# An epsilon add and one elementwise product moved to VectorE, constants folded later, loads and queues reordered

## What was changed

The epsilon add of the last graph's last layer norm goes from GpSimd to VectorE, and so does the product of nearness and adjacency for the first graph only. The VectorE function that made `1 + eps` and folded the batch-norm constants is cut in two: `shift_eps` stays at the front, `fold_norms` comes after the first split of x2T; `scaled_ident` waits for the first part alone. The loads are reordered, and the queues of the four compute engines too; 27 warm-up matmuls become 24.

```diff
@@ loads
             load_consts(D, START["ident"], "w0_het")
+            load_adjT(0)
             load_consts(START["ident"], LAYER_START, "front_const")
-            load_adjT(0)
+            load_adj(1)
             load_xT(1)
-            load_adj(1)
-            load_xT(2)
-            load_xT(3)
             load_x(0)
             load_adj(2)
+            load_xT(2)
+            load_adjT(1)
+            load_consts(LAYER_START, SPLIT_START, "layer_const")
+            load_split(0)
             load_x(1)
-            load_adjT(1)
+            load_adjT(2)
+            load_xT(3)
             load_adj(3)
-            load_consts(LAYER_START, SPLIT_START, "layer_const")
-            load_adjT(2)
-            load_split(0)
+            load_conv2()
             load_split(1)
-            load_conv2()
             load_split(2)
             load_x(2)
+            load_adjT(3)
             load_x(3)
-            load_adjT(3)
@@ GpSimd
-                pool.wait_ge(ready["setup_dve"], 1)
+                pool.wait_ge(ready["one_eps"], 1)
...
             def last_layer_norm(t):
 
-                pool.wait_ge(moments_ready[3], T * LAST + t + 1)
-                pool.tensor_scalar(var_eps[3][:, t:t + 1], moments[3][:, t, 1:2], EPS, None, ALU.add).then_inc(var_eps_ready[3], 1)
                 pool.wait_ge(var_eps_ready[3], BATCH + t)
...
             setup()
             degree_norm(0)
-            batch_norm_roots()
             scaled_ident()
+            self_loops(0)
             degree_norm(1)
-            self_loops(0)
             layer_norm(0, 0)
             degree_norm(2)
             self_loops(1)
-            self_loops(2)
             residual_bias(0)
+            batch_norm_roots()
             layer_norm(0, 1)
+            layer_norm(1, 0)
+            masks(0)
             degree_norm(3)
-            layer_norm(1, 0)
-            residual_bias(1)
             split_conv2(0)
             split_conv2(1)
             split_conv2(2)
             split_conv2(3)
-            masks(0)
+            residual_bias(1)
             residual_conv(0)
             layer_norm(1, 1)
-            near_edges(0)
...
@@ VectorE
+            def near_edges(n):
+
+                dve.wait_ge(ready["near"], n + 1)
+                dve.wait_ge(loaded["adjT"][n], 16)
+                wait(dve, "nmp_p", n)
+                dve.tensor_tensor(nearT[:], near[:], adjT_in[:, n].rearrange("p t n -> p (t n)"), ALU.mult).then_inc(ready["nearT"], 1)
...
+            def shift_eps():
+                dve.wait_ge(ready["front_const"], 16)
+                dve.tensor_scalar(one_eps[:], const("eps"), 1.0, None, ALU.add).then_inc(ready["one_eps"], 1)
+
             def fold_norms():
                 dve.wait_ge(ready["front_const"], 16)
-                free(dve.tensor_scalar(one_eps[:], const("eps"), 1.0, None, ALU.add))
...
                 dve.bn_aggr(moments[3][:, t], stats[3][:, t]).then_inc(moments_ready[3], 1)
+                dve.wait_ge(moments_ready[3], T * LAST + t + 1)
+                dve.tensor_scalar(var_eps[3][:, t:t + 1], moments[3][:, t, 1:2], EPS, None, ALU.add).then_inc(var_eps_ready[3], 1)
...
             split_rows()
-            fold_norms()
+            shift_eps()
             front_mix(0)
...
+            split_weights(0)
             gin_out(0)
-            split_weights(0)
+            setup_edges()
             gin_norm(0)
-            setup_edges()
             front_norm(1)
-            split_weights(1)
             split_x2T(0)
+            fold_norms()
             embeddings(0)
             split_c1(0)
             split_factors(0)
             gin_out(1)
-            front_mix(2)
+            split_weights(1)
+            near_edges(0)
+            gin_norm(1)
             conv_residual(0)
-            gin_norm(1)
+            split_weights(2)
...
@@ TensorE
-            warm(13)
+            warm(11)
             warm(1)
             warm(1)
             project_hom(0)
-            warm(1)
-            warm(1)
             project_het(0)
             front_aggregate(0)
-            project_het(1)
-            project_hom(1)
             warm(1)
             warm(1)
             warm(1)
             warm(1)
+            project_het(1)
+            project_hom(1)
+            warm(1)
             project_het(2)
-            warm(1)
             front_aggregate(1)
             gin_aggregate(0)
...
-            reset_x(0)
             near_sum(0)
-            state_x(0)
             turn_x2(1)
+            state_x(0)
+            reset_x(0)
             gates_conv(0)
...
```

More of the change, by code:

```diff
@@ L222, in gnn_stack_kernel @@
         products = """
-            w0_hom w0_het front_const layer_const conv2_loaded w_hi w_lo conv2_hi conv2_lo setup_dve setup_chain minus_half minus_we minus_ident bn_var bn_rstd stored
+            w0_hom w0_het front_const layer_const conv2_loaded w_hi w_lo conv2_hi conv2_lo setup_dve one_eps setup_chain minus_half minus_we minus_ident bn_var bn_rstd stored
             rows row_hi row_pair idle eps_ident adj_diag deg deg_eps norm hom_p het_p hom_in het gate_tanh agg0 hom_het gated mixed mixed_exp relu_part
@@ L435, in _ @@
             split_conv2(3)
-            masks(0)
+            residual_bias(1)
             residual_conv(0)
             layer_norm(1, 1)
-            near_edges(0)
+            residual_conv(1)
             layer_norm(2, 0)
-            residual_conv(1)
+            self_loops(2)
+            near_edges(1)
             layer_norm(0, 2)
+            residual_bias(2)
             masks(1)
-            near_edges(1)
-            residual_bias(2)
             layer_norm(1, 2)
+            layer_norm(2, 1)
             self_loops(3)
-            layer_norm(2, 1)
             residual_conv(2)
             layer_norm(0, 3)
-            masks(2)
             residual_bias(3)
             near_edges(2)
+            layer_norm(1, 3)
+            layer_norm(2, 2)
+            layer_norm(3, 0)
+            masks(2)
+            residual_conv(3)
+            masks(3)
+            near_edges(3)
             edge_bias(2, 6)
             edge_bias(2, 7)
[L456 to L461, removed]
             edge_bias(3, 0)
@@ L667, in _ @@
             degree(1)
-            front_het(1)
             front_exp(0)
-            front_hom(1)
             degree(2)
             front_gate(1)
+            front_hom(1)
+            front_het(1)
             front_gate(2)
             keep_hT(0)
+            split_weights(0)
             front_exp(1)
@@ L678, in _ @@
             degree(3)
-            split_weights(0)
-            front_het(2)
-            split_weights(1)
-            front_het(3)
-            front_hom(3)
             keep_x2T(0)
@@ L686, in _ @@
             split_conv2(1)
-            messages(0)
             split_conv2(2)
+            front_hom(3)
             keep_hT(1)
@@ L692, in _ @@
             hidden(1)
+            front_gate(3)
             squares(0)
+            messages(0)
             round_factors(0)
+            split_weights(1)
             split_weights(2)
             nearness(0)
+            front_het(2)
             conv_out(0)
             round_nmpT(0)
-            front_exp(2)
             keep_x2T(1)
             reset_gate(0)
+            front_exp(2)
+            update_gate(0)
             candidate(0)
-            update_gate(0)
             conv1_out(1)
-            front_gate(3)
             squares(1)
@@ L708, in _ @@
             keep_x3T(0)
-            messages(1)
             nearness(1)
+            front_het(3)
             round_keys(0)
@@ L715, in _ @@
             keep_values(0)
+            messages(1)
             exponentials(0, 0)
@@ L719, in _ @@
             seed(0, 3)
+            round_nmpT(1)
             hidden(2)
-            round_nmpT(1)
             exponentials(0, 1)
@@ L727, in _ @@
             exponentials(0, 2)
-            exponentials(0, 3)
+            front_exp(3)
             keep_turned(0, 1)
@@ L732, in _ @@
             seed(0, 7)
+            keep_x2T(2)
             update_gate(1)
-            keep_x2T(2)
             candidate(1)
-            front_exp(3)
+            exponentials(0, 3)
+            conv1_out(2)
             keep_turned(0, 2)
-            conv1_out(2)
             exponentials(0, 4)
             exponentials(0, 5)
+            squares(2)
+            messages(2)
+            round_factors(2)
+            keep_x3T(1)
+            keep_turned(0, 4)
             exponentials(0, 6)
-            squares(2)
-            keep_turned(0, 4)
-            keep_x3T(1)
+            seed(1, 0)
             exponentials(0, 7)
             keep_turned(0, 5)
-            messages(2)
-            round_factors(2)
             round_keys(1)
             round_queries(1)
-            seed(1, 0)
             keep_turned(0, 6)
@@ L755, in _ @@
             seed(1, 2)
+            exponentials(1, 0)
+            keep_values(1)
+            conv_out(2)
             seed(1, 3)
-            conv_out(2)
-            keep_values(1)
```

(135 more changed lines are left out.)

## The program it belongs to

```python
x = _layernorm(x + L0(x, adj))   # gated mix of a normalised aggregate and a linear part, elu
x = _layernorm(x + L1(x, adj))   # GIN: ((1 + eps) * x + adj @ x) @ W1 + b1, relu, @ W2 + b2
x = _layernorm(x + L2(x, adj))   # below
x = _layernorm(x + L3(x, adj, adj))   # attention, 8 heads, edge bias and mask from adj
# in L2:
    h = _bn(_conv1d(xc, conv1_w, 0), bn1_g, bn1_b, bn1_m, bn1_v)
    h = jax.nn.relu(h)
    h = _bn(_conv1d(h, conv2_w, 8), bn2_g, bn2_b, bn2_m, bn2_v)
    x_conv = jnp.transpose(jax.nn.relu(h + xc), (0, 2, 1))
    A = jnp.exp(-dist) * mask          # nearness times adjacency
    x_nmp = jnp.einsum('bnm,bmd->bnd', A, msg)
    # a GRU cell takes x_conv, x_nmp and x
```

## Where the time went without the edit

| | |
|---|---|
| time, median of 3 | 146.62 us (146.48 to 146.64) |
| profiled execution, its own time | 146.82 us |
| its span, slowest core | 144.9 us |
| spans of the 8 cores | 143.9 to 144.9 us |
| TensorE busy | 133.8 us, 92% |
| VectorE busy | 100.3 us, 69% |
| ScalarE busy | 98.2 us, 68% |
| GpSimd busy | 69.2 us, 48% |

### Its profile

One profiled execution on the slowest core, in us unless ns is written; L12 is line 12 of the kernel. 1 busy time (PEld: TensorE's weight loads), 2 busy tenths in 40 slices (PEclk: granted clock), 3 DMA queues, 4 the chain that ended last, 5 costly groups with the idle time before them and its releaser, 6 DMA issues.

```text
span 144.9 us, 3281 instructions; the slowest of 8 cores (143.9 to 144.9 us)
## 1 busy us (share of the span) xinstructions
PE 133.8 (92%) x1102; PEld 112.9 (78%) x1102; DVE 100.3 (69%) x365; ACT 98.2 (68%) x229; POOL 69.2 (48%) x100
## 2 busy tenths in 40 slices
PE   6999788999899999999999999999999999899960
PEld 2475666899899987998997789999959987689530
DVE  6147567429579878989869188797785886397462
ACT  3448286992456668999996999997938755636520
POOL 2346785999304092130385902015760039998213
PEclk9999999999999999999999999999999999999998
DMA  4889997000000000000000000000010000000111
GB/s 109 160 232 274 328 297 264 14 0 0 7 0 0 0 0 5 0 0 2 5 0 0 7 0 0 0 5 2 0 36 5 0 0 0 0 5 2 41 36 36
DMA packets 4196, 6.78 MB, mean 47 GB/s; under 512 B 466, under 2 KB 2516, under 8 KB 4052
## 3 DMA queue, kind: packets, MB, share of 16 engines
q1 hardware_dynamic: 4180, 6.57, 15.5%
HBM read 6.05 MB, written 0.52 MB: 45 GB/s over the span
## 4 chain that ended last, share of the span: by engine, by line
PE 60%; POOL 11%; ACT 6%; DVE 6%; DMA 6%; issue 5%; SPq 4%; POOLq 0%; DVEq 0%; ACTq 0%
PE layer_bank_b L1382 11%; PE turn_bank L1522 8%; DMA adjT_in<-in_adjT 6%; PE att_bank L1549 5%; PE score_bank L1498 5%; POOL conv_lo L354 3%; SPq L251 3%; PE layer_bank_a L1413 3%; POOL mask L374 3%; PE node_bank L1337 2%; PE turn_bank L1528 2%; POOL nearT L391 2%; PE node_bank L1270 2%; PE node_bank L1344 1%; PE turn_bank L1312 1%
## 5 line engine op out<-in xcount | busy, mean ns | idle before, releaser
L319 POOL TENSOR_SCALAR var_eps<-moments 128x2 f32<-128x2 f32 x15 | 4.0, 270 | 51.3 <-DVE moments L897 51.0
L1058 DVE CUSTOM_DVE_ANT_0 weights<-score_bank,mask 128x256 f32<-128x256 f32 x44 | 16.2, 420 | 5.8 <-issue 4.1
L622 ACT ACTIVATE score_bank<-adj_in,minus_we 128x512 f32<-128x512 f32 x22 | 14.9, 692 | 4.3 <-DVE lowest L1058 4.3
L1522 PE MATMUL turn_bank<-consts,weights 128*128 128x128 f32 x112 | 17.1, 275 | 0.6 <-DVE lowest L1058 0.4
L630 ACT ACTIVATE weights<-weights,lowest 128x256 f32<-128x256 f32 x32 | 14.0, 508 | 0.9 <-DVE lowest L1058 0.9
L1522 PEld LDWEIGHTS turn_bank<-consts,weights 128*128 128x128 f32 x112 | 12.5, 140 | 2.1 <-issue 1.5
L366 POOL TENSOR_TENSOR edge<-edge,mask 128x512 f32<-128x512 f32 x10 | 11.7, 1168 | 0.8
L321 POOL TENSOR_TENSOR rstd<-var_eps,minus_half 128x2 f32<-128x2 f32 x15 | 11.0, 736 | 1.3
L639 ACT ACTIVATE weightsT<-turn_bank 128x512 f32<-128x512 f32 x12 | 7.2, 598 | 6.4 <-PE turn_bank L1528 6.2
L1382 PE MATMUL layer_bank_b<-c_lo,conv_hi 128*128 128x256 f32 x68 | 9.6, 288 | 0.0
L1277 PE MATMUL layer_bank_c<-idle 128*128 128x512 bf16 x27 | 8.3, 438 | 1.3 <-POOL idle L324 1.3
(11 more groups left out here) (266 smaller groups left out, 411.2 us busy)
## 6 DMA issues: line engine op xcount, KB each, us to landing
weightsT<-in_conv SPq DMA_DIRECT2D x1, 1088.0 KB, 12.7
adj_in<-in_adj SPq DMA_DIRECT2D x4, 256.0 KB, 6.6
adjT_in<-in_adjT SPq DMA_DIRECT2D x4, 256.0 KB, 8.5
xT_in<-in_xT SPq DMA_DIRECT2D x4, 128.0 KB, 5.7
x_in<-in_x SPq DMA_DIRECT2D x4, 128.0 KB, 9.7
consts<-in_packed SPq DMA_DIRECT2D x1, 512.0 KB, 8.7
consts<-in_packed SPq DMA_DIRECT2D x1, 384.0 KB, 10.1
out<-result SPq DMA_DIRECT2D x3, 128.0 KB, 1.7
```

What stands on the lines that cost most here:

```text
L622: act.activation(score_bank(a, h)[:], adj_in[:, a].rearrange("p t m -> p (t m)"), ACT.Copy, scale=minus_we[:, h:h + 1]).then_inc(ready["se ...
L1058: dve.tensor_tensor_reduce(out=weights[:, h % GH, cols], in0=score_bank(a, h)[:, cols], in1=bias[:, cols], scale=1.0, scalar=HUGE, op0=ALU ...
L1522: last = pe.matmul(turn_bank(a, h)[:, k * N + t * P:k * N + (t + 1) * P], weights[:, h % GH, t * N + k * P:t * N + (k + 1) * P], const("id ...
```

## A guess before measuring

TensorE was taken as nearly always busy from about 39 us to the tail, so the dense stretch's start, its holes and the tail decide: 0.8 + 0.2 + 0.3 = 1.3 us off 146.62 us gives 145.3 us, range 144.2 to 146.4 us.

## On the chip

Slower: a run takes 0.62% more time than it did.

The changed kernel is slower: 147.55 us median (4 runs), against 146.55 us for the kernel before beside it. The ratio is 1.0062, with a 95% interval of 1.0046 to 1.0079. One of the four runs, 163.01 us, had one die at clocks of 0.82 to 0.85 and is left out of the ratio. The profiled execution took 147.47 us by its own time, with a span of 145.7 us on the slowest core. The changed kernel has 25 warm-up matmuls, not 24 as was said ahead of the prediction: two fewer than the 27 before.

The account below looks back on a forecast made before the run.

Parts of the forecast that it names:

- all reordering of the queues: Engine queues: the remaining reordering, together with three fewer warm-up matmuls, was taken as neutral.
- the 0.8 us that it took for the front: Before the dense stretch: sooner transposed adjacency (0.9 us less transfer) and first graph's front bring about 0.8 us there.
- strongest way to slower: Dense stretch: in-order queues stall, multiply holding VectorE, first mask GpSimd before the fourth degree norm; costs about 2 us, 147.3 us.
- 0.5 us expected: First graph's front: about 0.5 us sooner, as VectorE no longer waits for batch-norm folding ahead of the first mix.
- The nearness product on VectorE: Nearness times adjacency: about 0.65 us on VectorE against 1.41 us on GpSimd; removes TensorE's 0.4 us hole, half counted.
- The tail: End of kernel: second epsilon add, 0.20 us on GpSimd between two roots, leaves the serial chain; 0.3 us with hand-over.

## Afterwards

### Why the prediction was wrong

The prediction said 145.3 us, with at most 146.4 us, and 0.79 for faster; the change measured 147.55 us against 146.55 us. Two of its steps failed: the one that set all reordering of the queues down as neutral, and the 0.8 us that it took for the front. The two placements behind them are about equally dear: putting back either one alone brings the time to that of the kernel before or below it.

**The main cause of the slowdown is the new order on GpSimd late in the kernel.** The masks of graphs 2 and 3, 1.95 and 1.92 us, now run from 98.65 to 103.17 us with one short operation between them, right ahead of graph 3's product of nearness and adjacency; before, the mask of graph 2 ran ahead of graph 2's product and that of graph 3 behind the product. Nearness was ready at 101.91 us, the product began at 103.14 us, and TensorE idled 0.65 us. With GpSimd's late order alone put back the kernel took 146.72 us beside 146.76 us for the kernel before: the loss was gone. The stretch from graph 3's convolution to the sum that uses the product shrank by 0.82 us, the largest single loss against the kernel before. The prediction had named a mask that holds GpSimd as its strongest way to slower, but meant the first mask, in the front; the one that cost was 75 us later, in a part of the diff that its sum leaves out. That the 147.3 us given for that case lie close to the 147.55 us measured is luck.

**The front's gain was there and was lost again.** The prediction took 0.8 us from the sooner transposed adjacency, and expected that at the dense stretch. The steps up to there held: the first graph's mix started 0.59 us sooner (0.5 us expected), the second front aggregate 0.81 us (medians of the cores), and the transpose of x2 1.24 us. But graph 0's second convolution began at 28.95 us against 28.91 us. The sum counted the folding of the batch-norm constants as taken out of VectorE's way and did not ask where it went. It went directly ahead of the activation that needs it, at 25 to 28 us, under GpSimd's subtractions, where two one-column operations took 1.23 and 1.12 us instead of 0.16 us. With the folding alone moved into VectorE's wait for GpSimd's root, at about 21.5 us, the convolution started 1.14 us sooner relative to the front and the kernel took 146.34 us beside 146.76 us for the kernel before. So the mechanism was right (a sooner front reaches the end, 1.0 of the 1.14 us did), and the term was sized 0.8 us where the kernel as changed had none of it.

The Trainium skill, "SBUF — State Buffer", section "Who interferes with whom", says that a VectorE instruction with two SBUF inputs contends with a GpSimd instruction that reads SBUF, and that the order of issue decides which of the two blocks. The traces agree: the 128x1 subtraction of two SBUF operands that began 0.07 us behind a GpSimd subtraction of 128x512 took 1.23 us and ended 0.03 us after it, and the same operation took 0.16 us where no such subtraction ran. In the other direction GpSimd's add on 128x2, mostly 0.22 us, took 0.84 us when it came behind VectorE's 0.93 us subtraction. In one case the measurement differs from the Trainium skill, and it decides: beside GpSimd's root, which reads SBUF too, the 128x1 operations took 0.16 us.

**The nearness product on VectorE was worth nothing.** The prediction counted 0.2 us, half of the 0.4 us for which TensorE stood. The duration was right (0.65 us expected, 0.68 us measured) and the hole ahead of the sum went. But VectorE's next outputs came later by about as much, and TensorE waits for those next: with this move alone the sum behind the convolution (its result plus the residual, on VectorE) started 0.65 us later. TensorE's sum with the product started 0.55 us sooner, the next graph's convolution 0.03 us sooner, and the kernel took 146.96 us beside 146.87 us.

**The tail was right and somewhat small.** 0.3 us was expected from the epsilon add leaving GpSimd; with that alone the stretch from the last weighing to the end took 5.20 us against 5.59 us, 0.39 us less.

**The rest.** By the medians, the changed kernel loses 0.30 us between the first two convolutions, 0.35 us up to graph 3's sum (0.82 us from GpSimd's order, less 0.47 us that go with the other queues'), gets 0.16 us back behind it, loses 0.56 us in the last graph's attention and gets 0.39 us in the tail: with 0.04 us at the start and 0.04 us between the second and the fourth convolution that is 0.74 us, the difference of the last results. Of the 0.56 us, putting back TensorE's and ScalarE's order gave 0.28 us. The other 0.28 us goes with a shift on VectorE (it adds the edge bias to the scores) that starts 0.45 us after its scores instead of 0.09 us. Its cause is not shown. The traces point to the place in VectorE's instruction stream: the kernel before has 440 recorded VectorE instructions ahead of this shift and an unusual step of 0.41 us instead of 0.35 us two operations later; with the product alone moved it is 442, and the step, 0.47 us, comes one operation later; with the changed queues it is 443, and the delay stands right ahead of the shift. Exactly 128 recorded instructions earlier in the changed kernel another operation starts 0.46 us after what it waits for, and 0.11 us in the kernel before. A run with instructions added on VectorE and nothing else changed would test this; there is none. The 0.30 us between the first convolutions was not tested. There the trace shows the second graph's norm held on GpSimd (0.84 us for a 0.22 us add, then 1.00 us for a 0.71 us root) beside VectorE's subtraction and the product, and VectorE waiting 0.60 us for that root ahead of the sum behind the convolution; that this is the cause of the 0.30 us is argued only.

With the folding moved and the late orders put back together the kernel took 145.34 us beside 146.76 us. That is the time that was predicted, from a kernel that is not the one that was changed.

### What to carry to other kernels

Where a diff moves a piece of work out of one engine's way, look up where it lands and what then waits for it: a small operation is cheap only where nothing holds the engine. In a reordered in-order queue, read for each product that a busy engine waits for what now stands ahead of it; here two 1.9 us operations with slack were put ahead of one without any. When an operation moves to a faster engine to close a hole, the gain is what is left after that engine's own successors came later.

### What the runs showed of the hardware

- Operations of 128x1 with two SBUF inputs on VectorE took 1.12 and 1.23 us beside GpSimd's subtractions of 128x512, ending 0.02 and 0.03 us after them, and 0.15 to 0.16 us otherwise. A third, between the two, took 0.15 us at 26.72 us, as one of GpSimd's subtractions ended (26.77 us) and the next began (26.74 us).
- GpSimd's root (a power on 128x2, about 0.7 us) did not hold VectorE. With the folding moved, the two operations of 128x1 took 0.16 us each, at 21.86 and 22.12 us, while GpSimd ran a root from 21.68 to 22.40 us.
- VectorE started the same shift 0.09 us after its scores in the kernel before and 0.45 to 0.47 us after them in all kernels with the changed queues, on every core, and another operation, 128 recorded instructions earlier, 0.46 to 0.48 us after its release instead of 0.11 us. With two more VectorE instructions ahead than before, the unusual step moved one operation earlier. That fits a delay bound to a place in VectorE's instruction stream; it was not tested.
